# The first block of x scaled ahead of the last weight tile, and the adjacency turned two tiles ahead instead of three

**Profile.** How to read it: one execution, slowest core, us unless ns; L and a number is a source line. 1 busy time by engine, 2 the same in 40 slices (tenths; PEclk the granted TensorE clock), 3 DMA queues, 4 the chain that set the end, 5 groups by cost and what they waited for, 6 DMA issues and landing times.

```text
span 327.4 us, 4840 instructions
## 1 busy us (share of the span) xinstructions
PE 309.2 (94%) x1929; PEld 254.4 (78%) x1929; DVE 188.5 (58%) x334; ACT 122.1 (37%) x253; POOL 53.8 (16%) x54
## 2 busy tenths in 40 slices
PE   2978999998899999999999999999999999999993
PEld 1756886887788888888888888888888888888882
DVE  6998999723645515356622476766913444225664
ACT  3638798645443510143521031316503543220000
POOL 2100000002004990510000012121860000001111
PEclk9999999999999999999999999999999999999998
DMA  6282300200010000000800000008000000000121
GB/s 214 67 282 85 90 0 2 66 2 2 3 64 1 2 0 4 2 1 0 308 14 0 0 2 0 0 4 286 7 0 0 2 0 0 2 4 32 66 94 67
DMA packets 11454, 14.52 MB, mean 44 GB/s; under 512 B 4514, under 2 KB 4898, under 8 KB 11428
## 3 DMA queue, kind: packets, MB, share of 16 engines
q1 hardware_dynamic: 11428, 14.15, 13.2%
HBM read 12.02 MB, written 2.12 MB: 43 GB/s over the span
## 4 chain that ended last, share of the span: by engine, by line
PE 88%; DVE 7%; issue 2%; ACT 1%; DMA 1%; POOLq 0%; POOL 0%; SPq 0%; ACTq 0%
PE psum L706 76%; PE psum L764 6%; PE psum L692 3%; DVE hot L1040 2%; PE psum L811 1%; DVE sel L1032 1%; DVE hot L1035 1%; PE psum L748 1%; DVE wm_low L1125 1%; DVE wgt_low L1112 1%; PE psum L770 1%; DMA src_i<-in_src 1%; ACT hot L509 1%; PE psum L804 0%; ACT cnt L509 0%
## 5 line engine op out<-in xcount | busy, mean ns | idle before, releaser
L495 POOL TENSOR_TENSOR small<-small 128x1 f32<-128x1 f32 x16 | 11.9, 743 | 154.4 <-DVE small L1315 154.4
L764 PEld LDWEIGHTS psum<-hot,sel 128*128 128x128 bf16 x512 | 28.5, 101 | 6.8 <-issue 6.4
L764 PE MATMUL psum<-hot,sel 128*128 128x96 bf16 x512 | 32.3, 215 | 1.5 <-DVE hot L1040 1.3
L706 PE MATMUL psum<-at_high,x_high 128*128 128x512 f32 x64 | 25.8, 403 | 0.6 <-DVE x_low L1236 0.6
L1112 DVE SCALAR_TENSOR_TENSOR y_low<-psum,small,y_high 128x512 fp32r<-128x512 f32 x16 | 11.9, 750 | 24.2 <-ACT y_high L509 24.2
L706 PE MATMUL psum<-at_low,x_high 128*128 128x512 f32 x64 | 25.1, 392 | 0.0
L706 PE MATMUL psum<-at_high,x_low 128*128 128x512 f32 x64 | 24.9, 390 | 0.0
L706 PE MATMUL psum<-cnt,x_high 128*128 128x512 f32 x64 | 24.9, 389 | 0.0
L706 PE MATMUL psum<-y_low,at_high 128*128 128x512 f32 x64 | 24.9, 389 | 0.0
L706 PE MATMUL psum<-cnt,x_low 128*128 128x512 f32 x64 | 24.9, 389 | 0.0
L706 PE MATMUL psum<-y_high,at_high 128*128 128x512 f32 x64 | 24.9, 389 | 0.0
(11 more groups left out here) (183 smaller groups left out, 746.8 us busy)
## 6 DMA issues: line engine op xcount, KB each, us to landing
wg_raw<-in_L_gnn_W_gcn SPq DMA_DIRECT2D x2, 1024.0 KB, 5.6
x_raw<-in_x SPq DMA_DIRECT2D x8, 256.0 KB, 2.6
xs<-in_x SPq DMA_DIRECT2D x1, 2048.0 KB, 9.2
w_raw<-in_L_gnn_W SPq DMA_DIRECT2D x2, 1024.0 KB, 8.0
out<-xs SPq DMA_DIRECT2D x8, 256.0 KB, 2.0
wm_raw<-in_L_gnn_W_mlp SPq DMA_DIRECT2D x1, 1024.0 KB, 8.0
wm_next<-in_L_gnn_W_mlp SPq DMA_DIRECT2D x1, 1024.0 KB, 8.8
col_scale<-scales SPq DMA_DIRECT2D x2, 512.0 KB, 5.7
```

The lines of the kernel that those rows point to most:

```text
L495: pool.tensor_tensor(r[:, 1:2], r[:, 0:1], power[:, 0:1], ALU.pow).then_inc(rstd_ready, 1)
L706: ins = pe.matmul(dest, s, m, start=first and n == 0, stop=end and n == len(pairs) - 1, skip_group_check=True)
L764: ins = pe.matmul(sums[1 if k == 0 else 0], stationary, moving, start=False, stop=False, skip_group_check=True)
```

**Timings so far.**

| what | value |
|---|---|
| time, median of 3 (lowest, highest) | 329.17 us (329.12, 329.42) |
| profiled execution: time, span of the core | 329.18 us, 327.4 us |
| TensorE matmul busy | 309.2 us, 94% of the span |
| VectorE / ScalarE / GpSimd busy | 58% / 37% / 16% |
| chain that ended last, by engine | PE 88%, DVE 7%, issue 2%, ACT 1%, DMA 1% |
| mean granted clock of TensorE | 0.997 of full |

**Computes.**

```
A = zeros(1024, 1024).at[src, dst].add(edge_weight)
dinv = where(A.sum(1) > 0, A.sum(1) ** -0.5, 0);  A_norm = dinv[:, None] * A * dinv[None, :]
h = x
for l in range(2):
    h = A_norm @ h
    h = leaky_relu((h @ W_gcn[l] + b_gcn[l]) @ W_mlp[l] + b_mlp[l], 0.01)
x = layernorm(x + h)
h = relu(gcn_conv(x, edges and self-loops, W1, b1))      # counts of edges, normalised by degree
x = layernorm(x + gcn_conv(h, edges and self-loops, W2, b2))
```

**Patch.** After the loop, ScalarE and VectorE treat the first block of x first, then tile 0 of `at`, then the last tile of `wc1`, and from there each tile of `at` in front of its block of x (as before). On TensorE two tiles of `at` are turned before product 0 in place of three, and tile j + 2 is turned behind product j in place of tile j + 3.

```diff
@@ ScalarE, in the loop
                 for name, i, k0, k1 in fillers.get(c, []):
-                    if k1 == KD and name != "prep":
+                    if k1 == KD and name != "prep" and c < CH - 1:
                         upper_fill(name, i)
@@ ScalarE, behind the loop
+            upper_x(0)
             upper_at("at", 0, 0)
-            for j in range(NB):
+            upper_fill("wc1", KD - 1)
+            for j in range(1, NB):
+                upper_at("at", 0, j)
                 upper_x(j)
-                if j + 1 < NB:
-                    upper_at("at", 0, j + 1)
@@ TensorE
-            for j in range(3):
+            for j in range(2):
                 turn_adjacency("at", 0, j)
@@
-                if j + 3 < NB:
-                    turn_adjacency("at", 0, j + 3)
+                if j + 2 < NB:
+                    turn_adjacency("at", 0, j + 2)
                 if j >= 4:
                     for k in range(2 * (j - 4), 2 * (j - 3)):
                         turn_adjacency("at_b", 1, k)
@@ VectorE
-            lower_fill("wc1", 3)
+            lower_x(0)
             lower_at("at", 0, 0)
-            for j in range(NB):
+            lower_fill("wc1", KD - 1)
+            for j in range(1, NB):
+                lower_at("at", 0, j)
                 lower_x(j)
-                if j + 1 < NB:
-                    lower_at("at", 0, j + 1)
```

**Estimate beforehand.** The prediction took TensorE to bound the stretch and summed -0.8 (front) + 0.44 (open turn) + 1.2 + 1.65 (bank waits) = +2.5 us, giving 331.6 us, range 330.6 to 332.3.

**Effect.** The edit cost 0.76% of the run time.

| | before | after |
|---|---|---|
| time, median (lowest to highest) | 329.38 us (329.12 to 329.87, 6 runs) | 331.94 us (331.70 to 332.18, 6 runs) |
| span of the profiled execution | 327.4 us | 330.2 us |
| TensorE matmul busy | 309.2 us | 309.6 us |
| mean granted clock | 0.997 | 0.995 |

The ratio is 1.0076, with a 95% interval of 1.0066 to 1.0087: slower by about 2.56 us. TensorE does the same 1929 matmuls in nearly the same busy time; what grew is its idle time. Lines of the kernel after are one higher than before from line 611 on (L706 is now L707, L1112 is L1113).

The account below looks back on a forecast made before the run.

Parts of the forecast that it names:

- TensorE's products set the end behind this stretch: From 111.40 us TensorE runs 206.81 us of products without a break, so any loss or gain ahead reaches the end.
- The front gains 0.8 us: Ahead of product 0: x block 0 is split earlier, so the first product starts near 82.6 in place of 83.38 us.
- The turn of the third tile no longer hides: Behind product 0: the turn of tile 2, before in the shadow ahead of that product, now costs 0.44 us.
- The bank waits cost about 1.2 and 1.65 us: After products 4 and 5: TensorE sits out evictions before at_b 1 and at_b 2 take the banks of at 6 and 7.
- Products keep their data with two ahead: In the products: one product of 2.76 us covers a tile's splitting, so no product waits for its data.
- GpSimd starts about 4 us later and has slack: Later work of GpSimd: starts about 4 us later, but has slack.
- The sum, +2.5 us: Whole kernel: front gain, open turn and two bank waits, -0.8 + 0.44 + 1.2 + 1.65 us.
- The way to the other side: Bank waits do not appear and the turn of tile 2 hides, leaving only the 0.8 us gain: 328.4 us; faster given 0.05.

**Why the prediction was right.**

The kernel became slower by 2.56 us (329.38 to 331.94; ratio 1.0076, 1.0066 to 1.0087), and the main cause is two waits of TensorE for a PSUM bank, 1.20 and 1.63 us. With two tiles of the adjacency turned ahead, the last two tiles of the first half (`at` 6 and `at` 7) are turned with only one turn, and with none, between them and the tiles of the second half that take over their banks, and TensorE stands until ScalarE and VectorE have split the one just turned. Giving the second half's tiles other banks, with no instruction moved, brought the time down to 330.13 us; turning three ahead from the first product on removed both waits and brought it to 329.14 us.

- *TensorE's products set the end behind this stretch, so a loss there reaches it one to one.* Right: the run of products behind it lasted 206.75 us, after 206.81, and the stretch from `dinv` to its start grew by 2.53 us, which is the growth of the median within 0.03.
- *The front gains 0.8 us, as the first block of x no longer waits behind the last weight tile.* The mechanism was right, the size 0.05 too large: the first product came 2.47 us after `dinv`, before 3.22, a gain of 0.75 us. The last link is now the low part of the turned tile. With the new order alone and three tiles ahead there was no gain: the third turn waits for the last weight tile's bank, and the kernel took 329.68 us against 329.34 of the kernel before.
- *The turn of the third tile no longer hides in the wait ahead of the first product and costs 0.44 us behind it.* Right: 0.44 us of turn stand behind the first product.
- *The bank waits cost about 1.2 and 1.65 us.* They measured 1.20 and 1.63. The rule that gave them: a bank is free 2.1 us after its turn starts; take off the turns that TensorE can do meanwhile, 0.44 us each. Three small terms of it were off and nearly cancelled. The next turn began 2.0 us after the one it waited for (98.61 to 100.61 and 103.88 to 105.89 us), as the hand-over took about 0.05 us and not 0.14. The turns done meanwhile, the awaited tile's own among them, took 1.03 and 0.60 us off that and not 0.87 and 0.44, as they begin 0.16 us before the product ahead of them ends. And the turns behind a wait took 0.22 us longer than in the open flow, which the sum had left out. So 2.00 - 1.03 + 0.22 = 1.19 and 2.01 - 0.60 + 0.22 = 1.63 us: that the sizes came out within 0.02 us is luck, the path they stand for is not. With other banks, which put one more turn in between, the second wait fell to 1.20 us.
- *Products keep their data with two ahead.* Right: in the kernel after, the low part of the sixth product's block of x was written at 98.02 us, while the fifth product still ran, and the sixth started at 101.03, behind the turn that waited until 100.61. It did not pass that turn, though its operands were ready. The Trainium skill, page "TensorE: Matmul & The Clock Gate", Part 2, says that matmuls stay in program order and only weight loads are pulled ahead; the trace agrees, with the product 0.42 us behind the turn.
- *GpSimd starts about 4 us later and has slack.* It began its counts at 107.65 us after 102.79, 4.9 us later, or 4.5 from the `dinv` instruction, in place of about 4: under-sized, but without a cost, since the products behind it ran unbroken.
- *The sum, +2.5 us.* With the measured sizes -0.75 + 0.44 + 1.20 + 1.63 = +2.52 us. The forecast of 331.6 us stood on a median of 329.17 us; the kernel before had 329.38 with the later runs included, which is 0.21 of the 0.34 us that it fell short. The way to the other side, that the banks come free in time, did not occur, and the turn that was to hide in it cost its 0.44 us.

**What to carry to other kernels.**

When the depth of a lookahead is cut, check two distances: from a tile to its own consumer, and from a tile to the next tile that takes its buffer. Here the first stayed long enough and the second fell to zero and one turn, where the tile stream changed from one ring of buffers to another that shares them. A shorter lookahead can be kept for the start alone: two ahead in front of the first product and three behind it kept the gain at the front and cost no wait. With one more turn in the open that left 0.34 us in its profile, which its time (329.14 us against 329.34, ratio 0.9984 to 1.0003) doesn't separate from no change.

**What the runs showed of the hardware that was not expected.**

With two tiles ahead and the old order of splitting, TensorE stood 1.89 us (81.55 to 83.44 us) in front of the first product, after a stretch in which it was busy (all of the 2 us from 79 to 81). The granted clock then fell to 0.50 of full from about 84.0 to 87.3 us, while the matmuls were already running again, and the first product took 4.58 us in place of 2.99. Over the whole span the mean granted clock of that run was 0.991, and 0.992 and 0.991 in two others (334.40 and 334.00 us); a fourth run took 332.51 us with a mean of 0.997. The kernel with the new order and three ahead stood 1.80 us at the same place; its first product took 2.77 us, and its ten runs, 329.44 to 330.05 us, show no such step. One kernel thus shows both outcomes, and one with nearly the same idle time shows no fall: the idle time alone doesn't settle it as far as these runs tell, and what decides it stays open. Only one of the four runs has a profile; that the two others at 334 us lost their time in the same way is read from their mean clock alone. The Trainium skill, page "TensorE: Matmul & The Clock Gate", Part 1, gives the array's clock as 1.2 GHz in the cold state and 2.4 GHz in the warm one; the 0.50 and 1.00 of full in the stretches agree.
